# Graph layer with residual layernorm on eight cores: eight ring slots instead of eleven, the powers one group sooner, banks exchanged in the tail

**Trace summary.** One profiled execution on the slowest core, in us unless ns is written; L12 is line 12 of the kernel. 1 busy time (PEld: TensorE's weight loads), 2 busy tenths in 40 slices (PEclk: granted clock), 3 DMA queues, 4 the chain that ended last, 5 costly groups with the idle time before them and its releaser, 6 DMA issues.

```text
span 281.8 us, 3425 instructions; the slowest of 8 cores (277.0 to 281.8 us)
## 1 busy us (share of the span) xinstructions
PE 146.7 (52%) x880; PEld 97.4 (35%) x880; DVE 154.4 (55%) x299; ACT 137.5 (49%) x262; POOL 83.3 (30%) x102
## 2 busy tenths in 40 slices
PE   0055553527367555553565583866677505155680
PEld 0011111112114111142465482875567305045560
DVE  0214444748283956659697457564546653454641
ACT  0864737467673673314632516156446735533631
POOL 8000000000000075057635253354544771430012
PEclk9999996867757757575786768657977755657796
DMA  6999999999999999999999999999999999999802
GB/s 174 293 321 344 348 344 340 344 345 340 342 342 341 301 328 334 340 339 335 340 343 343 344 339 320 316 344 337 360 343 341 331 334 349 345 330 344 359 8 76
DMA packets 13848, 89.76 MB, mean 319 GB/s; under 512 B 2730, under 2 KB 2730, under 8 KB 3184
## 3 DMA queue, kind: packets, MB, share of 16 engines
q0 software_dynamic: 8784, 54.74, 56.6%
q1 hardware_dynamic: 5040, 34.74, 37.1%
HBM read 98.63 MB, written 0.52 MB: 352 GB/s over the span
## 4 chain that ended last, share of the span: by engine, by line
DMA 48%; PE 18%; issue 14%; DVE 6%; SPq 5%; ACT 3%; POOL 2%; POOLq 1%; DVEq 1%; ACTq 0%
DMA ring<-own_t 23%; DMA ring<-rest,row_at 17%; PE ps_out L940 12%; DMA t_store<-own_t,row_at 8%; PE ps_out L888 3%; SPq L347 2%; SPq L340 2%; DVE parts L687 2%; ACT junk L472 1%; PE ps_out L983 1%; ACT ring L482 1%; DVE t_store L556 1%; POOL dinv L428 1%; PE ps_idx L931 1%; POOL ring L415 1%
## 5 line engine op out<-in xcount | busy, mean ns | idle before, releaser
L415 POOL DMA_INDIRECT ring<-rest,row_at x60 | 63.3, 1055 | 164.9 <-DVE row_at L543 92.4
L482 ACT ACTIVATE ring<-ring 128x1088 f32<-128x1088 f32 x60 | 66.1, 1104 | 28.0 <-DMA ring<-rest,row_at 27.9
L472 ACT ACTIVATE junk<-ring 128x1024 bf16<-128x1024 f32 x56 | 58.7, 1048 | 41.7 <-DMA ring<-own_t 41.7
L687 DVE TENSOR_REDUCE parts<-ring 128x1 f32<-128x960 f32 x60 | 67.9, 1147 | 16.5 <-DMA ring<-rest,row_at 10.8
L940 PE MATMUL ps_out<-support,t_store 128*128 128x128 f32 x224 | 46.1, 390 | 29.3 <-DVE support L704 29.2
L940 PEld LDWEIGHTS ps_out<-support,t_store 128*128 128x128 f32 x224 | 43.3, 297 | 31.3 <-issue 31.3
L888 PE MATMUL ps_out<-ring,hot 128*32 128x512 f32 x224 | 48.5, 1012 | 0.1
L489 ACT COPY x_t<-ps_turn 128x128 f32<-128x128 f32 x15 | 3.9, 261 | 57.7 <-PE ps_turn L948 57.7
L868 PE MATMUL ps_rank<-marks,before 128*128 128x4 bf16 x14 | 2.3, 164 | 46.2 <-DVE marks L518 46.2
L518 DVE TENSOR_SCALAR marks<-col_abs 128x4 bf16<-128x4 f32 x14 | 2.4, 169 | 42.8 <-ACT junk L472 42.7
L868 PEld LDWEIGHTS ps_rank<-marks,before 128*128 128x128 bf16 x14 | 1.4, 102 | 62.5 <-issue 62.5
(11 more groups left out here) (121 smaller groups left out, 133.5 us busy)
## 6 DMA issues: line engine op xcount, KB each, us to landing
ring<-own_t SPq DMA_DIRECT2D x28, 1024.0 KB, 29.9
own_block<-own_cols SPq DMA_DIRECT2D x4, 1024.0 KB, 33.3
ring<-rest,row_at POOLq DMA_INDIRECT x60, 17.6
base_w_bias<-consts SPq DMA_DIRECT2D x1, 640.0 KB, 19.7
out<-base_w_bias SPq DMA_DIRECT2D x2, 256.0 KB, 2.0
t_store<-own_t,row_at POOLq DMA_INDIRECT x1, 22.5
```

The lines of the kernel that those rows point to most:

```text
L415: nc.gpsimd.indirect_dma_start(out=a_load(g, h), out_offset=None, in_=rest[h], in_offset=bass.IndirectOffsetOnAxis(ap=row_at[:, g:g + 1], ...
L472: nc.scalar.activation(junk[:, k % 2], c_tile(k), ACT.Abs, accum_out=col_abs[:, k:k + 1])\
L482: nc.scalar.activation(share, share, ACT.Copy, accum_out=parts[:, g, H + h:H + h + 1])\
L687: nc.vector.tensor_reduce(parts[:, g, h:h + 1], a_part(g, h)[:, 0:V_COLS], AX_X, ALU.add)\
```

**Starting point.**

| | before |
|---|---|
| median time, 3 runs | 283.58 us (283.46 to 283.84) |
| profiled execution | 283.41 us, span of its slowest core 281.8 us |
| spans of all cores | 277.0 to 281.8 us |
| busy share PE, DVE, ACT, POOL | 52%, 55%, 49%, 30% |
| direct loads (q1) | 34.74 MB |
| indirect gathers (q0) | 54.74 MB in 60 ring gathers and one for t_store |
| chain that ended last | DMA 48%, PE 18%, issue 14% |

**Task.**

```python
def gnn(x, adjacency, W, b):          # x 8192 x 128, adjacency 8192 x 8192 f32
    a_hat = adjacency + eye
    dinv = sum(a_hat, axis=1) ** (-0.5)
    a_norm = dinv[:, None] * a_hat * dinv[None, :]
    support = x @ W.T + b
    return a_norm @ support

x = layernorm(x + gnn(x, adj, W, b), axis=-1)
```

**Change tried.** The ring has 8 slots. A direct load waits for the packing of the load eight before it, a gather for the sums of the gather eight before it, so that exactly two groups of four quarters fit. The power of a group comes after the gathers of the group two (was three) behind which it lies. In the tail ScalarE takes banks 1 and 3 and VectorE banks 0 and 2, where it was the other way round.

```diff
--- before.py
+++ after.py
@@ -50,7 +50,7 @@
 PART = N // H
 
 V_COLS = 960
-RING = 11
+RING = 8
 TURNS = SLOTS // 4
 CT = 8
 CHUNKS = TILES // CT
@@ -451,11 +451,11 @@
 
             for g in range(GROUPS):
                 gather(g)
-                if g >= 3:
-                    root(g - 3)
-                if g == EXTRA_AT + 3:
+                if g >= 2:
+                    root(g - 2)
+                if g == EXTRA_AT + 2:
                     extra_groups(pool, extra_group)
-            for g in range(GROUPS - 3, GROUPS):
+            for g in range(GROUPS - 2, GROUPS):
                 root(g)
             for f in range(OT // 4):
                 four = slice(4 * f, 4 * f + 4)
@@ -498,13 +498,13 @@
                 sum_part(g, 2)
                 sum_part(g, 3)
 
-            for q in range(0, PAIRS, 2):
+            for q in range(1, PAIRS, 2):
                 act.wait_ge(out_done, q + 1)
                 for r in (2 * q, 2 * q + 1):
-                    done = nc.scalar.activation(squares[:, q + r % 2], own_rows(r), ACT.Square, scale=F ** -0.5,
+                    done = nc.scalar.activation(squares[:, r // 2 + r % 2 - 1], own_rows(r), ACT.Square, scale=F ** -0.5,
                                                 accum_out=mean_var[:, r, 1:2])
                 done.then_inc(squared, 1)
-            for q in range(0, PAIRS, 2):
+            for q in range(1, PAIRS, 2):
                 act.wait_ge(rstd_ready, q // 2 + 1)
                 for r in (2 * q, 2 * q + 1):
                     done = nc.scalar.activation(base[:, r], own_rows(r), ACT.Copy, scale=rstd[:, r:r + 1])
@@ -834,7 +834,7 @@
                 for r in (2 * q, 2 * q + 1):
                     nc.vector.bn_stats(stats[:, r], own_rows(r)).then_inc(stats_ready, 1)
                 for r in (2 * q, 2 * q + 1):
-                    dve.wait_ge(stats_ready, r - q)
+                    dve.wait_ge(stats_ready, r - q + 1)
                     nc.vector.bn_aggr(mean_var[:, r], stats[:, r]).then_inc(var_ready, 1)
 
             def add_eps(f):
@@ -850,12 +850,12 @@
                 nc.vector.tensor_tensor(base[:, pair], ps_out[:, q * BANK:q * BANK + 2 * F].rearrange("p (r f) -> p r f", f=F),
                                         rstd[:, pair].unsqueeze(2).to_broadcast([P, 2, F]), ALU.mult).then_inc(normed_v, 1)
 
-            bank_var(1)
+            bank_var(0)
             add_eps(0)
-            bank_var(3)
+            bank_var(2)
             add_eps(1)
-            norm(1)
-            norm(3)
+            norm(0)
+            norm(2)
 
         @block.tensor
         def _(pe):
```

**After the run.** Slower: a run takes 2.6% more time than it did.

| | before | after |
|---|---|---|
| median time | 283.58 us (5 runs, 283.46 to 285.21) | 291.67 us (5 runs, 289.8 to 292.17) |
| ratio of the runs, 95% interval | | 1.0255 (1.0224 to 1.0287) |
| profiled execution, span of its slowest core | 283.41, 281.8 us | 289.8, 288.1 us |
| VectorE's wait for the powers, slowest core | 29.0 us | 3.8 us |
| SyncE's wait for ring slots, slowest core | 35.9 us | 68.8 us |

The account below looks back on a forecast made before the run. The prediction took the transfers to bound the kernel. It summed 283.6 + 0.3 (change from loads to gathers) - 0.3 (tail), less a little for an earlier final chain, to 283.5 us, range 282.3 to 285.5.

Parts of the forecast that it names:

- The transfers bound the kernel: Whole kernel: DMA busy share 0.9 or more in nearly every slice, about 340 GB/s from the fourth slice to the gathers' end.
- In the steady stage three slots less leave 9 us of queue: Steady stage: three slots less take about 8 us from a gather's 17.6 us in the queue, leaving some 9 us.
- At the change of stages the queue is nearly empty at about 129 us; 0.3 us as the mean loss: Change from loads to gathers: direct loads and eight gathers moved at about 129 us, queue nearly empty; mean loss 0.3 us.
- worst case: Change of stages and behind small overflow group: some DMA engines idle 2 us in all, 285.5 us; slower by over 0.2%: 0.32.
- Fewer gathers beside the last direct loads bring the packing forward: Change of stages: last direct loads land some us sooner, bringing forward the packing and the first gather needing a summed slot.
- The earlier powers are worth 0: Powers two groups behind shorten VectorE's stalls before the scaling, 29.0 us in all, but VectorE is off the critical path: 0.
- The exchanged banks give 0.3 us: Tail: with ScalarE on the last bank, the end of the work on it comes about 0.3 us sooner: minus 0.3.

**Why the prediction was wrong.**

The prediction was 283.5 us, no change that counts; measured were 291.67 us, ratio 1.0255 (1.0224 to 1.0287), outside its range of 282.3 to 285.5 us.

**The main cause.** With eight slots the DMA queue runs empty once, where the direct loads give way to the gathers: by 113 us every core has issued six gathers, where it had issued nine before, and the seventh needs the slot of the last direct loads, which comes free only at about 120 us. From 110 to 150 us the eight cores move 284.6 GB/s in the mean instead of 340.3: 2.2 MB per core or 6.6 us of the 7.2 lost. With eleven slots and nothing else put back the ratio to the kernel before was 1.0041 (1.0011 to 1.0071). With eleven slots and the waits of eight only up to the fourth group of gathers it was 1.0173; with the waits of eight only from the fifth group on, 1.0073. The rates over the change of stages order the kernels as their times do, with two that lie close exchanged; of these two, the kernel with the first power one group later also has a lower rate from 150 to 250 us, 332.9 GB/s against 335.8 before, which is another 0.9 us. The rates are of one execution each. Missing time is the shortfall from 340.3 GB/s over 40 us, at 336 GB/s; the interval is that of the ratio, times 283.6 us.

| kernel | GB/s, 110 to 150 us, mean of 8 cores | missing | measured beside before |
|---|---|---|---|
| as changed | 284.6 | 6.6 us | +7.2 us (6.4 to 8.1) |
| waits of eight slots only up to the fourth group | 285.5 | 6.5 us | +4.9 us (3.0 to 6.8) |
| eight slots, first group's slots back sooner | 311.5 | 3.4 us | +4.2 us (2.4 to 5.9) |
| waits of eight slots only from the fifth group | 325.6 | 1.7 us | +2.1 us (1.2 to 2.9) |
| eleven slots, powers two groups behind | 326.0 | 1.7 us | +1.2 us (0.3 to 2.0) |
| the same, first power one group later | 330.1 | 1.2 us | +1.9 us (1.2 to 2.7) |
| only the banks exchanged | 338.4 | 0.2 us | -0.7 us (-1.4 to -0.1) |

**Step by step.**

- "The transfers bound the kernel." Right, and this is why the hole costs its full length: the bytes are the same and the rate elsewhere was already at its level. By the Trainium skill, page "Perfetto Trace Analysis", section "Optimization Strategy", one looks for the gaps on the most-contended engine and for the semaphore that blocks there, and a gap that repeats can mean too few buffers. The trace agrees with the first half; here it is one stretch of 30 us with a mean of 5.6 us idle, not a repeated gap, and still it was the buffers.
- *In the steady stage three slots less leave 9 us of queue.* The conclusion held: with the waits of eight slots only from the fifth group on, the eight cores moved 334.9 GB/s in the mean from 150 to 250 us, against 335.8 in the kernel before and 336.3 in the changed one. The working was off: the prediction took 8 of the 17.6 us that a gather is in the queue, but on core 7 the median from issue to landing is 16.3 us in the changed kernel and 16.1 before. At 2.7 us a gather that is six on their way in both, an estimate; so five of eleven slots held landed data and only two of eight do. The engines that sum the quarters now wait for data instead: ScalarE 65.3 us in all where it was 27.9, VectorE 39.1 where it was 10.8 (slowest cores).
- *At the change of stages the queue is nearly empty at about 129 us; 0.3 us as the mean loss.* This is the step that failed, with 6.6 us in the place of 0.3. The prediction added up the direct loads and eight gathers and found them moved at about 129 us, without asking when the last two of the eight are issued. On core 0 of the changed kernel these waited for the last packing and started at 120.07 and 121.38 us, when the loads and the six gathers ahead of them had nearly run out: the DMA was 36% busy from 120 to 122 us. The kernel before had nine gathers issued by 110.90 us on that core. Then the next two pairs waited for engines that were finishing the first stage: the ninth gather started at 128.78 us behind the degrees of the core's own rows, the eleventh at 135.53 behind VectorE's third sum. The queue could have moved the six gathers from the seventh to the twelfth, 0.89 MB each, in about 16 us, and they were issued over 16.8 us, but two at a time with 7.4 and 4.5 us between the pairs, and the bytes came late after an issue to an empty queue: behind the one at 128.78 us, itself 1.94 us long, the rate was 47 GB/s from 130 to 132 us and 235 from 132 to 134 us. The prediction had named this place in its worst case too, with 2 us of idle engines there and behind the small overflow group together; at the change of stages alone the idle time was 5.6 us.
- *Fewer gathers beside the last direct loads bring the packing forward.* It did not show: TensorE's last packing started at 114.9 us in the changed kernel and at 114.5 before, in the mean of the eight cores, and the first gather that needs a summed slot at 128.78 us, where that was 127.61 before (slowest cores).
- Part of the hole is the order of the engines, which hold landed slots, and not the number of slots alone. This is shown by the kernel that keeps eight slots and sums the first group before it takes the core's own degrees: its ninth to twelfth gathers started at 122.7 to 126.6 us on core 0, its idle DMA time fell from 5.6 to 2.6 us, and its ratio was 1.0147 (1.0085 to 1.0209). Some 3 of the 7 us came back.
- *The earlier powers are worth 0.* Not so with eleven slots: powers two groups behind cost 0.66% there (1.0041 against 0.9975 with powers three groups behind and the same exchanged banks), because GpSimd runs in order and gathers with free slots wait behind a degree that is not summed: the thirteenth started at 136.31 us, right behind the first power, where it was 129.47 before. VectorE's wait for the powers did fall, from 29.0 to 3.8 us, and that this is worth nothing where the transfers bound was right. With eight slots GpSimd had waited for nearly the same sums to get its next slot, and the first power, at 137.84 us, waited for nothing more; so this cost and that of the ring overlap. How much of the 2.55% the order bears with eight slots was not measured, since by the kernel's text eight slots with powers three groups behind lock: the third and fourth gather of a group would wait for VectorE's sums of the group two before it, which stand behind the scaling by that very power.
- *The exchanged banks give 0.3 us.* Right: 0.25 us in the tail on core 0, from 5.11 to 4.86 us between the last scaling and the last norm, 0.23 or 0.24 us on the other cores, and a ratio of 0.9975 (0.9952 to 0.9998) for the exchange alone.

**What stays open.** The changed kernel (1.0255) and the one with the waits of eight only up to the fourth group (1.0173) have the same hole; their intervals touch, and the 0.8% between them is not attributed. Late waits of eight added 0.3% to the kernel with eleven slots, within the intervals. Nor does any run show what the earlier powers cost beside the eight slots.

**What to carry to other kernels.**

In this kernel the depth of the ring was set by its worst moment, not by its steady stage: at every change of stages list, transfer by transfer, when each can be issued with fewer slots, by the times of the trace, and compare that with when the queue runs out. A sum of bytes over the slots is not enough, since a slot counts only once its transfer is issued, and landed data still hold slots while the engines that read them finish other work. On an engine that issues transfers in order, work that waits for a result belongs behind those transfers that are already free to go.

**What the runs showed of the hardware.**

The DMA's busy share does not tell the rate. On core 0 of the changed kernel the stretch from 140 to 144 us has a share of 1.01 at 303 GB/s, where core 3 of the kernel before has 0.98 at 348. Over 110 to 150 us the mean idle time of the eight cores is 5.6 us, but the missing bytes are worth 6.6 us. The share alone understated this hole; the GB/s beside it give its price.
